# Experts 2 to 7: the inner norm is turned through DRAM and VectorE instead of by TensorE; one GpSimd sum is moved in batch 0

**Profile.** One profiled execution on the slowest core, in us unless ns is written; L12 is line 12 of the kernel. 1 busy time (PEld: TensorE's weight loads), 2 busy tenths in 40 slices (PEclk: granted clock), 3 DMA queues, 4 the chain that ended last, 5 costly groups with the idle time before them and its releaser, 6 DMA issues.

```text
span 623.4 us, 9619 instructions
## 1 busy us (share of the span) xinstructions
PE 607.6 (97%) x2960; PEld 507.2 (81%) x2960; DVE 486.2 (78%) x912; ACT 386.4 (62%) x669; POOL 299.5 (48%) x355
## 2 busy tenths in 40 slices
PE   8999989999999999999999999999999999999995
PEld 7877878878888878888878878887878787878884
DVE  6879867888977888977978778887686858586765
ACT  4783455674545682556585325678687776869663
POOL 4871903774304874205874020873736455463331
PEclk9999989999999999999999999999999999999999
DMA  7102341003332002422015104336161625346203
GB/s 270 58 1 68 69 101 39 30 2 101 103 68 68 2 34 68 113 55 67 0 35 169 53 3 166 103 107 205 61 202 51 202 73 179 111 144 193 88 5 102
DMA packets 58018, 55.61 MB, mean 89 GB/s; under 512 B 16128, under 2 KB 53760, under 8 KB 57984
## 3 DMA queue, kind: packets, MB, share of 16 engines
q1 hardware_dynamic: 57280, 54.26, 28.7%
q10 hardware_dynamic: 704, 0.93, 0.5%
HBM read 43.24 MB, written 11.94 MB: 89 GB/s over the span
## 4 chain that ended last, share of the span: by engine, by line
PE 74%; ACT 9%; POOL 6%; DVE 5%; issue 4%; DMA 1%; ACTq 0%; DVEq 0%; SPq 0%; POOLq 0%
PE A L61 15%; PE A L62 14%; PE A L63 14%; PE W L61 10%; PE W L63 10%; PE W L62 10%; ACT l L1034 2%; ACT l5T L1049 2%; DVE xa L1529 2%; ACT l_hi L1048 1%; ACT h L1064 1%; POOL x1o L612 1%; DMA xin<-in_x 1%; ACT g L1079 1%; DVE h_lo L1548 1%
## 5 line engine op out<-in xcount | busy, mean ns | idle before, releaser
L891 ACT ACTIVATE kn_hi<-W 128x512 fp32r<-128x512 f32 x64 | 38.0, 594 | 105.2 <-DVE W L1365 105.2
L61 PE MATMUL A<-kn_hi,v_lo 128*128 128x512 f32 x256 | 100.5, 392 | 0.0
L62 PE MATMUL A<-kn_lo,v_hi 128*128 128x512 f32 x256 | 100.4, 392 | 0.0
L63 PE MATMUL A<-kn_hi,v_hi 128*128 128x512 f32 x256 | 100.2, 391 | 0.0
L1548 DVE TENSOR_TENSOR h_lo<-h,h_hi 128x512 fp32r<-128x512 f32 x64 | 47.1, 743 | 40.9 <-ACT h L1064 40.9
L1063 ACT ACTIVATE h_hi<-A,b1c 128x512 fp32r<-128x512 f32 x64 | 44.3, 692 | 38.5 <-PE A L63 31.6
L744 POOL TENSOR_TENSOR w_lo<-w_raw,w_hi 128x512 fp32r<-128x512 f32 x32 | 46.0, 1442 | 40.3 <-ACT w_hi L1090 40.3
L61 PEld LDWEIGHTS A<-kn_hi,v_lo 128*128 128x128 f32 x256 | 48.4, 189 | 10.9 <-issue 0.6
L63 PEld LDWEIGHTS A<-kn_hi,v_hi 128*128 128x128 f32 x256 | 48.5, 189 | 10.3
L62 PEld LDWEIGHTS A<-kn_lo,v_hi 128*128 128x128 f32 x256 | 48.4, 189 | 10.2
L1351 DVE TENSOR_TENSOR kn_lo<-W,kn_hi 128x512 fp32r<-128x512 f32 x64 | 43.9, 686 | 15.2 <-ACT kn_hi L891 13.8
(11 more groups left out here) (238 smaller groups left out, 1722.0 us busy)
## 6 DMA issues: line engine op xcount, KB each, us to landing
w_raw<-in_w SPq DMA_DIRECT2D x16, 1024.0 KB, 7.4
xres<-in_x SPq DMA_DIRECT2D x8, 512.0 KB, 3.6
x_dram<-xres SPq DMA_DIRECT2D x8, 512.0 KB, 3.1
xf<-x_dram SPq DMA_DIRECT2D x16, 256.0 KB, 2.8
xr<-x_dram SPq DMA_DIRECT2D x16, 256.0 KB, 8.7
out<-xr SPq DMA_DIRECT2D x14, 256.0 KB, 2.5
xin<-in_x SPq DMA_DIRECT2D x3, 1024.0 KB, 5.6
hats_dram<-xhat SPq DMA_DIRECT2D x6, 512.0 KB, 2.9
```

The source lines that it names most:

```text
L61: nc.tensor.matmul(out, w_lo, x_hi, start=start, stop=False)
L62: nc.tensor.matmul(out, w_hi, x_lo, start=False, stop=False)
L63: return nc.tensor.matmul(out, w_hi, x_hi, start=False, stop=stop)
L891: nc.scalar.activation(kn_hi[:, n % KR, :], W[n % 2][:, :], ACT.Copy).then_inc(kn_hi_ready, 1)
```

**Timings so far.**

- time, median of 3 runs: 624.47 us (623.59 to 624.97)
- profiled execution: own time, span: 625.24 us, 623.4 us
- PE busy: 607.6 us, 97% of the span
- DVE busy: 486.2 us, 78%
- ACT busy: 386.4 us, 62%
- POOL busy: 299.5 us, 48%
- granted TensorE clock, mean: 0.996 of full speed
- all waits of PE for h_lo (L1548): 2.1 us in 6
- all waits of PE for kn_lo (L1351): 3.5 us in 3, longest 2.3
- the L841 pass (hat) waiting for L569 on POOL: 5.0 us, once
- VectorE's turn of a 128x512 tile in blocks (L1257): 684 ns median
- one x4_turned pass (L1529), two in a row: 2.05 us the pair
- inner, four passes (L1034), one expert: 2.07 us
- DMA: normed tokens to DRAM (512 KB), back (four of 128 KB): 2.9 us, 3.2 us to landing

**Computes.**

```python
# x: (4, 1024, 256), all f32
x = x + layernorm(attn(layernorm(x)))          # 4 batches: gated attention, E = 512
x = x + layernorm(ffn(layernorm(x)))
def ffn(x):                                    # 4096 tokens, D = 256, 8 experts, DFF = 1024
    x_attn = (layernorm(x) * ln_g + ln_b) @ attn_w + attn_b + x
    g = x_attn.reshape(2, 8, 256, 256)         # expert e has tokens 256e.. of each half: 512 tokens
    h = gelu(g @ w1[e] + b1[e])
    y = h @ w2[e] + b2[e]
    return gelu(y @ next_w + next_b)           # then layernorm and the residual, above
```

**Change tried.** For experts 2 to 7 `l5` is written in a grouped order, stored to DRAM, loaded back as blocks and transposed by VectorE into `xa`; the TensorE transposes are left to experts 0 and 1. `inner(e + 2)` stands at the end of expert e, where `inner(e + 1)` stood in its step 2. The passes of the turn stand in steps 3, 4 and 5. In batch 0 GpSimd's `shortcut` stands behind both halves of `normalise`.

```diff
+        def by_blocks(e):
+            return not (isinstance(e, int) and e < 2)
+        def turned_tile(e, k):
+            return xa[:, k, :] if by_blocks(e) else turn_bank(e, k)[:, :]
...
+            def store_l5(e):
+                wait_apart(sp, (x0_loaded, 16), (l5_ready, e + 1))
+                sp.dma_start(inners_v, l5[:, :, :]).then_inc(l5_stored, 16)
+            def load_l5(e):
+                wait_apart(sp, (x0_loaded, 16), (l5_stored, 16 * (e - 1)))
+                for j in range(NQD):
+                    sp.dma_start(l5[Q * j:Q * (j + 1), :, :].rearrange("r t (i c) -> r (t i) c", c=2 * Q),
+                                 inners_q[j]).then_inc(l5_loaded, 16)
...
             with sp.Fori(2, NX - 2) as e:
                 load_ratio(e + 1)
+                load_l5(e + 1)
                 load_x(e + 2)
                 load_w1(e + 1)
                 load_w2(e + 1)
                 load_residual(e - 1)
                 store_ratio(e + 2)
+                store_l5(e + 2)
                 store(e - 1)
...
                         normalise(b + 1, h)              # GpSimd, stage2
                         normalise_once(b + 1, h)
-                        if is_first(b) and h == 0:
-                            shortcut(b)
+                    if is_first(b):
+                        shortcut(b)
...
             def inner(e):                                # ScalarE
-                act.wait_ge(etr_done, 2 * e)
+                if by_blocks(e) and not (isinstance(e, int) and e == 2):
+                    act.wait_ge(l5_turned, 2 * e - 4)
+                else:
+                    act.wait_ge(etr_done, 2 * e)
...
+                    if by_blocks(e):
+                        into, source = grouped(into), plain(source)
...
                     if f == 2:
-                        if not last:
+                        if first:
                             inner(e + 1)
                         w2_high(e, 3)
...
                     if f == 3 and not last:
                         turned(e + 1, 0)
+                    if f == (3 if first else 4) and not last:
                         turned(e + 1, 1)
...
                     w1_high(e + 1, 1)
                     y_high(e, 1)
+                if ahead:
+                    inner(e + 2)
...
+            def turn_blocks(e, k):                       # VectorE
+                dve.wait_ge(l5_loaded, 16 * NQD * (e - 1))
+                dve.wait_ge(xa_ready, 2 * e)
+                nc.vector.transpose(xa[:, k, :].rearrange("p (m r) -> p m r", r=Q), blocks(l5, k)
+                                    ).then_inc(l5_turned, 1)
...
+                    if f == 3 and not first and not last:
+                        turn_blocks(e + 1, 0)
+                        turn_blocks(e + 1, 1)
                     if f == 3 and not first:
                         gstats(e - 1)
-                    if f == 3 and not last:
+                    if f == (3 if first else 4) and not last:
                         l5_low(e + 1, 0)
+                        x4_turned(e + 1, 0)
                         l5_low(e + 1, 1)
-                        x4_turned(e + 1, 0)
+                    if f == (3 if first else 5) and not last:
                         x4_turned(e + 1, 1)
...
-                    if f == 3 and not last:              # TensorE
-                        if first:
-                            pe.wait_ge(a_ready, 4 * B)
+                    if f == 3 and first:
+                        pe.wait_ge(a_ready, 4 * B)
                         turn(e + 1, 0)
                         turn(e + 1, 1)
```

More of the change, by code:

```diff
@@ L80, in program @@
     ratios = nc.dram_tensor("ratios", [HALF], f32, kind="Internal").ap()
+    inners = nc.dram_tensor("inners_dram", [HALF, H], f32, kind="Internal").ap()
     hats = nc.dram_tensor("hats_dram", [T, H], f32, kind="Internal").ap()
@@ L325, in program @@
         x2_ready = sem("x2_ready")
+        inners_v = inners.rearrange("(t p) d -> p t d", p=P)
+        inners_q = inners.rearrange("(m r) (j c) -> j r m c", r=Q, j=NQD)
         xe_v = x2.rearrange("(m e t p) d -> m e p t d", m=2, e=NX, p=P)
@@ L358, in program @@
         l5_ready = sem("l5_ready")
+        l5_stored = sem("l5_stored")
+        l5_loaded = sem("l5_loaded")
+        l5_turned = sem("l5_turned")
         etr_done = sem("etr_done")
@@ L510, in _ @@
             store_half(1)
+            store_l5(2)
             load_ratio(2)
+            load_l5(2)
             load_x(3)
@@ L516, in _ @@
             store_ratio(3)
+            store_l5(3)
             store(0)
@@ L525, in _ @@
                 store_ratio(e + 2)
+                store_l5(e + 2)
                 store(e - 1)
             load_ratio(NX - 1)
+            load_l5(NX - 1)
             load_w1(NX - 1)
@@ L1033, in inner @@
                 for t in range(TH):
-                    last = nc.scalar.activation(l5[:, t, :], xf[:, t, :], ACT.Identity, bias=e6[:, t, :],
-                                                scale=e4[:, t, :])
+                    into, source = l5[:, t, :], xf[:, t, :]
+                    if by_blocks(e):
+                        into, source = grouped(into), plain(source)
+                    last = nc.scalar.activation(into, source, ACT.Identity, bias=e6[:, t, :], scale=e4[:, t, :])
                 last.then_inc(l5_ready, 1)
             def turned(e, k):
-                act.wait_ge(etr_done, 2 * e + k + 1)
+                if by_blocks(e):
+                    act.wait_ge(l5_turned, 2 * e + k - 3)
+                else:
+                    act.wait_ge(etr_done, 2 * e + k + 1)
                 act.wait_ge(attn_done, 2 * e)
@@ L1047, in turned @@
                 gain, shift = col[:, C_FG + k:C_FG + k + 1], col[:, C_FB + k:C_FB + k + 1]
-                nc.scalar.activation(l5_hi[:, k, :], turn_bank(e, k)[:, :], ACT.Identity, bias=shift, scale=gain)
-                nc.scalar.activation(l5T[:, k, :], turn_bank(e, k)[:, :], ACT.Identity, bias=shift, scale=gain
+                nc.scalar.activation(l5_hi[:, k, :], turned_tile(e, k), ACT.Identity, bias=shift, scale=gain)
+                nc.scalar.activation(l5T[:, k, :], turned_tile(e, k), ACT.Identity, bias=shift, scale=gain
                                      ).then_inc(l5_staged, 1)
@@ L1529, in x4_turned @@
                 nc.vector.tensor_tensor(xa[:, k, :].rearrange("d (t p) -> d t p", p=P),
-                                        turn_bank(e, k)[:, :].rearrange("d (t p) -> d t p", p=P),
+                                        turned_tile(e, k).rearrange("d (t p) -> d t p", p=P),
                                         ratio_row[:, :].rearrange("d (p t) -> d t p", t=TH), ALU.mult
```

**After the run.** The edit hardly moved the run time (+0.43%).

| | before | after |
|---|---|---|
| time, median of 5 runs each | 624.47 us (623.09 to 625.29) | 626.83 us (626.64 to 627.38) |
| ratio, with its 95% interval | | 1.0043 (1.0030 to 1.0057) |
| profiled execution: own time, span | 625.24, 623.4 us | 626.64, 624.8 us |
| six experts, by TensorE's first product with `nw_hi` in each | 28.8 to 28.95 us each, 173.4 in all | 28.4 to 30.6 us each, 178.2 in all |
| TensorE starts the last score product (`q_hi`, `k_lo`) of the attention part at | 371.39 us | 368.04 us |

The account below looks back on a forecast made before the run. TensorE was taken as the bound (607.6 us busy of a 623.4 us span). Gains of 4.7 + 2.1 + 3.9 = 10.7 us, less 1 us given back on VectorE, gave 614.6 us, range 611.5 to 619.0.

Parts of the forecast that it names:

- 1.6 us of slack per expert: VectorE finishes xa_lo at 470.74, TensorE needs it at 472.35; TensorE coming 1.2 us earlier uses up most of that.
- Eight transposes per expert go, 4.7 us: TensorE, experts 1 to 6: eight transposes leave each expert, 0.78 us each time, 4.7 us gained in all.
- The waits for h_lo in the step of the turn end, 2.1 us: TensorE waits for h_lo behind VectorE's ratio products, 2.1 us over the run; spreading passes over steps 3 to 5 ends most.
- Batch 0: 2.3 us of wait and 1.6 us of slow matmuls: Batch 0: moving GpSimd's shortcut sums ends TensorE's kn_lo wait and eight slow matmuls after it, 3.9 us gained.
- VectorE gets two transposes of 0.68 us and gives back about 0.2 us per expert: VectorE, in its half without idle time: two added block transposes per expert cost about 0.2 us each expert, 1 us in all.
- The trip takes 2.9 us out and 3.2 us back and is in time near 484 us: DRAM trip, starting near 475 us at an expert's turn: about 2.9 us out, 3.2 us back, in time for 484.
- ScalarE's inner passes hide at the turn of the expert: ScalarE's four inner passes (2.07 us) precede the first hidden step but hide, since up(2) comes only after next_layer.
- The way to the other side: Trip lands 3 us after VectorE asks; TensorE loses about 2.8 us in six experts, about 630 us; slower overall 0.05.

**Why the prediction was wrong.**

The prediction was 614.6 us (10.7 us gained and 1 us given back, which adds up to 614.8); the kernel took 626.83 us against 624.47, slower instead of faster. The main cause: VectorE, which was to have 1.6 us of slack per expert, was held up twice over, by GpSimd passes that now run beside its own w1 passes (12.6 us over the run) and by a DRAM trip that lands up to 1.2 us after VectorE asks for it. Either alone takes back more than the whole gain of the experts (with batch 0's move alone the kernel took 622.5 us). With both taken away the kernel took 616.4 us; with GpSimd's passes alone left 624.1 us, with the late trip alone left 626.1 us, with both 626.8 us.

- **"Eight transposes per expert go, 4.7 us."** Right: 48 matmuls are gone. With trip and long GpSimd passes left out, so that nothing else held TensorE up, an expert took 27.8 us against 28.95; the old wait for h_lo is in that difference too.
- **"The waits for h_lo in the step of the turn end, 2.1 us."** Right: none of the six is left in that step. Others took their place at the end of the expert.
- **"Batch 0: 2.3 us of wait and 1.6 us of slow matmuls."** The mechanism was right and the size was off: the move alone measured 2.0 us (622.49 against 624.46 us), not 3.9. TensorE's 2.29 us wait for kn_lo became one of 0.34 us and the matmuls at half clock behind it are gone, but TensorE now waits 0.92 us for o_lo ahead of it. Trace against trace 2.4 us are left; the medians show less, since only some executions of the kernel before seem to have the half-clock stretch.
- **"VectorE gets two transposes of 0.68 us and gives back about 0.2 us per expert."** This step failed. The transposes took what was forecast (0.69 us). But the slack was counted with every other VectorE pass at its old length. The passes on w1 in step 2 and at the expert's end went from 0.68 and 0.84 us to 1.78 and 2.29 us, since GpSimd's passes now run beside them. With the late trip of the next point, TensorE lost 11.0 us in new waits from expert 1 on, 6.0 for h_lo at the last `down`, 3.1 for y_lo and 1.9 for h, and 0.1 us more in the first matmul after each of the 13. That outweighs 4.7 us of transposes and 3.1 us of old waits (all counted from start to start in the traces); with smaller delays the six experts lost 4.8 us.
- **"The trip takes 2.9 us out and 3.2 us back and is in time near 484 us."** This step failed too: from the end of ScalarE's `inner` passes to the last block it took 11.7 us, not 6.1. The parts came from the attention stage, where the load is issued with nothing between it and its store. Here 512 KB of results and the 256 KB ratio row are issued between them, and the four issues take 2.0 us. The blocks land after 4.8 us in the median and the last one, in the expert shown, after 7.0: at 485.28, where VectorE asked at 484.2. With the load issued directly behind its store (and GpSimd's long passes cut) it landed in 3.2 us and the kernel took 617.4 us.
- **"ScalarE's inner passes hide at the turn of the expert."** Right for TensorE, which never waited for them there. But taking them out of step 2 is what let ScalarE release GpSimd's pass on w2 about 2 us sooner, into the w1 pass.
- **The way to the other side** that the prediction named, a late trip that stops VectorE, was half of the cause; the lateness was 0 to 1.2 us, not 3.

Why each half hides the other: when GpSimd's long passes were cut, VectorE reached the turn sooner and its wait for the trip grew from 3.2 to 10.0 us; when the trip was taken away, the held-up w1 passes still left h_lo and y_lo late. A test of one part alone would have cleared that part wrongly.

That work was not the limit is shown by the kernel in which nothing was left out: the load issued behind its store, `w2_high(e, 3)` moved into step 3 and `y_low(e, 1)` put ahead of the w1 pass took 617.95 us against 623.70 us of the kernel before beside it (ratio 0.9902, 0.9885 to 0.9920). How much of this the load order and each of the two moved passes give with GpSimd's work in full was not run apart.

**What to carry to other kernels.**

When passes are moved, go through every VectorE pass with two SBUF inputs and ask which GpSimd pass will now run beside it: a pass of 0.68 us became one of 2.3 without any change of its own. Price a DRAM trip by what stands between its store and its load in the issuing queue, not by the same trip elsewhere. And where two causes lie in one loop, take both away before clearing either.

**What the runs showed of the hardware that was not expected.**

- VectorE's subtraction of two SBUF tiles (128x512, 0.68 us) ended 0.54 us after the GpSimd pass beside it, twice in the expert shown (1.78 and 2.29 us). Transposes and statistics, with one tensor input, kept their 0.69 and 1.36 us beside a streaming GpSimd pass.
- With a small GpSimd pass, a `pow` of 128x4 elements, it was the GpSimd pass that became longer (changed kernel's trace). With no VectorE pass of two SBUF inputs beside it, it took 1.01 us (365.53 us). Where h_lo had started 0.26 us before it, it took 1.29 us (467.91); where a w1 pass began 0.09 us after it, 1.65 us (466.29). Both times it ended 0.86 or 0.87 us after VectorE's pass, which kept its 0.69 us. But a w1 pass that began 0.44 us into the `pow` of 335.27 us took 0.68 us, and the `pow` 1.02 us. The Trainium skill's page "SBUF — State Buffer", section "Who interferes with whom", has the port held for the whole instruction; for this last pair the trace shows no hold.
- The same four block loads landed in 3.0 to 3.2 us (medians of two kernels) directly behind their store and in 4.8 us behind 768 KB of other transfers of the same queue. The Trainium skill's page "DMA: Bandwidth & Descriptors", section "Two DMAs through the same engine are not ordered", says that within one queue of one DMA engine descriptors start in order; these medians agree with that.
